# Eight PSUM banks instead of four in the projection stages of a recurrent layer

### What does this kernel compute?

```python
xn = layernorm(x)
xx = shift_by_one_token(xn) - xn
xk, xv, xr, xg = (xn + xx * tm for tm in (tm_k, tm_v, tm_r, tm_g))
r = xr @ Wr.T;  k = xk @ Wk.T;  v = xv @ Wv.T;  g = sigmoid(xg @ Wg.T)
w = exp(-exp(time_decay)); eu = exp(time_first)
# per token t and channel, a = b = 0 at first:
#   ek = exp(k[t]);  wkv[t] = (a + eu*ek*v[t]) / (b + eu*ek)
#   a = w*a + ek*v[t];  b = w*b + ek
s = layernorm(sigmoid(r) * wkv * g @ Wo.T) * ln_g + ln_b
w_t = clip(round(weight / mean(abs(weight))), -1, 1)       # ternary weight
y = x + s * silu(xn @ (w_t * scale).T + bias)
```

### What was edited?

Both matmul stages allocate eight PSUM banks of 128 x 512 float32 where they had four. Group g goes to bank g mod 8, and TensorE begins it once the eviction of group g - 8 has been done. Nothing else is changed: the instructions of every engine, their order, and the weight buffers are the same.

```diff
--- before.py
+++ after.py
@@ -186,6 +186,7 @@
                 sk += 1
 
         b = snap()
+        NBK = len(shared["ps"])
         wbf = shared["wbf"]
         mwstg = shared["mwstg"]
         mwm2 = shared["mwm2"]
@@ -295,7 +296,7 @@
                 s = specs[p]
                 t0, t1 = s["tcs"][tj]
                 ocg = h * OH + oc
-                bank = ps[g % NB]
+                bank = ps[g % NBK]
                 e.wait_ge(sem["smm"], b["smm"] + g + 1)
                 ev = s["evac"]
                 if ev in ("exp_row", "copy_row"):
@@ -371,9 +372,9 @@
                     for oc in range(OH):
                         for tj, (t0, t1) in enumerate(s["tcs"]):
                             g = GRP0[p] + h * ngh[p] + oc * ntc[p] + tj
-                            bank = ps[g % NB]
-                            if g >= NB:
-                                e.wait_ge(sem["sev"], b["sev"] + g - NB + 1)
+                            bank = ps[g % NBK]
+                            if g >= NBK:
+                                e.wait_ge(sem["sev"], b["sev"] + g - NBK + 1)
                             for ic in range(CH):
                                 mm = e.matmul(bank[:, :t1 - t0],
                                               wbf[hh % 2][:, ic,
@@ -391,7 +392,8 @@
                     quant=quant, store_ap=store_ap, bias_vec=bias_vec,
                     dst=dst, wkv_bf=wkv_bf, y_dst=y_dst, wait_y=wait_y)
 
-    def make_shared(es, tag, n_tok, want_quant, want_row, want_sig, want_g2):
+    def make_shared(es, tag, n_tok, want_quant, want_row, want_sig, want_g2,
+                    nps=8):
         ec = es.enter_context
         sh = {"es": es}
         sh["wbf"] = [ec(nc.sbuf_tensor(tag + "wbf%d" % i, [128, CH, HC], BF16))
@@ -407,7 +409,7 @@
         sh["g2st"] = ([ec(nc.sbuf_tensor(tag + "g2s%d" % i, [128, 512], BF16))
                        for i in range(2)] if want_g2 else None)
         sh["ps"] = [ec(nc.psum_tensor(tag + "ps%d" % i, [128, 512], F32))
-                    for i in range(NB)]
+                    for i in range(nps)]
         return sh
 
     es1 = contextlib.ExitStack()
@@ -686,9 +688,10 @@
         carry_a = ec(nc.sbuf_tensor("carry_a", [128, CH], F32))
         carry_b = ec(nc.sbuf_tensor("carry_b", [128, CH], F32))
         ps = [ec(nc.psum_tensor("rgo_ps%d" % i, [128, 512], F32))
-              for i in range(NB)]
+              for i in range(8)]
         blk = es.enter_context(nc.Block())
         b = snap()
+        NBK = len(ps)
         cnt_scv0 = cnt["scv"]
 
         ntc = len(TC_OWN)
```

### What does the profiler show before the change?

How to read it: one execution, slowest core, us unless ns; L and a number is a source line. 1 busy time by engine, 2 the same in 40 slices (tenths; PEclk the granted TensorE clock), 3 DMA queues, 4 the chain that set the end, 5 groups by cost and what they waited for, 6 DMA issues and landing times. The chain is left out here.

```text
span 1803.4 us, 12048 instructions; the slowest of 8 cores (1791.4 to 1803.4 us)
## 1 busy us (share of the span) xinstructions
PE 821.1 (46%) x3834; PEld 362.1 (20%) x3834; DVE 600.2 (33%) x977; ACT 465.1 (26%) x605; POOL 119.3 (7%) x190
## 2 busy tenths in 40 slices
PE   0410002402684739999903633648445346684000
PEld 0100000101242314544401211213112122231000
DVE  0069990001000000566025055452555110001844
ACT  0710002411212112122212333333433323326400
POOL 0012220000000000012100000000000110000001
PEclk9955555556796869999956767868778678897555
DMA  6013334676434362564165344364444443200067
GB/s 204 8 58 126 141 134 175 228 233 186 135 126 153 115 222 99 169 205 155 39 189 151 79 115 139 116 188 131 116 152 142 110 118 94 82 1 0 0 219 246
DMA packets 86910, 238.91 MB, mean 132 GB/s; under 512 B 11584, under 2 KB 15680, under 8 KB 84800
## 3 DMA queue, kind: packets, MB, share of 16 engines
q1 hardware_dynamic: 52128, 139.57, 26.2%
q0 software_dynamic: 20896, 76.56, 12.3%
q10 hardware_dynamic: 13824, 22.03, 3.7%
HBM read 180.44 MB, written 53.48 MB: 130 GB/s over the span
## 5 line engine op out<-in xcount | busy, mean ns | idle before, releaser
L960 PE MATMUL rgo_ps<-mov_rg,rgo_wbf 128*128 128x512 bf16 x1024 | 245.6, 405 | 273.6 <-ACT sr_sb L920 99.4
L378 PE MATMUL g1ps<-mov_kv,g1wbf 128*128 128x512 bf16 (+1 forms) x1536 | 260.7, 334 | 173.1 <-ACT g1row L307 88.2
L777 ACT ACTIVATE rgo_wbf<-rgo_mw 128x512 bf16<-128x512 f32 x192 | 119.5, 629 | 307.7 <-DMA rgo_mw<-wr 114.0
L378 PEld LDWEIGHTS g1ps<-mov_kv,g1wbf 128*128 128x128 bf16 x1536 | 131.1, 99 | 302.5 <-issue 188.3
L960 PEld LDWEIGHTS rgo_ps<-mov_rg,rgo_wbf 128*128 128x128 bf16 x1024 | 104.6, 103 | 414.5 <-issue 309.7
L960 PE MATMUL rgo_ps<-wkv_sb,rgo_wbf 128*128 128x512 bf16 x512 | 116.7, 392 | 75.1 <-DVE wkv_sb L886 40.8
L619 PE MATMUL ps_sc<-fs_a,ones 128*1 128x512 f16 x64 | 29.8, 620 | 218.1 <-ACT fs_a L607 218.1
L243 DVE CAST g1wbf<-g1mwstg 128x1024 bf16<-128x1024 f32 x32 | 22.2, 694 | 292.6 <-PE g1ps L378 117.4
L378 PE MATMUL g1ps<-xn_sb,g1wbf 128*128 128x512 bf16 x512 | 110.8, 379 | 0.7 <-DVE g1wbf L240 0.7
L307 ACT ACTIVATE g1row<-g1ps 128x512 f32<-128x512 f32 (+1 forms) x96 | 46.0, 490 | 180.0 <-PE g1ps L378 179.9
L960 PEld LDWEIGHTS rgo_ps<-wkv_sb,rgo_wbf 128*128 128x128 bf16 x512 | 51.3, 101 | 140.5 <-issue 84.2
(11 more groups left out here) (120 smaller groups left out, 893.4 us busy)
## 6 DMA issues: line engine op xcount, KB each, us to landing
fs_w<-wf SPq DMA_DIRECT2D x16, 1024.0 KB, 5.8
g1mwstg<-wk SPq DMA_DIRECT2D x32, 512.0 KB, 4.9
g1mwstg<-wv SPq DMA_DIRECT2D x32, 512.0 KB, 5.1
g1mwstg<-wf SPq DMA_DIRECT2D x32, 512.0 KB, 4.4
rgo_mw<-wr SPq DMA_DIRECT2D x64, 256.0 KB, 3.8
rgo_mw<-wg SPq DMA_DIRECT2D x64, 256.0 KB, 3.2
rgo_mw<-wo SPq DMA_DIRECT2D x64, 256.0 KB, 3.2
x_sb<-x SPq DMA_DIRECT2D x16, 576.5 KB, 15.4
```

Source lines behind the costliest of these rows:

```text
L378: mm = e.matmul(bank[:, :t1 - t0], wbf[hh % 2][:, ic, oc * 128:(oc + 1) * 128], s["mov"][:, ic, t0:t1], start=(ic == 0), stop=(ic == CH - 1))
L777: e.activation(wbf[ss % 2][:, ic, :], mwstg[jj % 2][:, :], AF.Copy).then_inc(sem["scs"], 1)
L960: mm = e.matmul(bank[:, :t1 - t0], wbf[ss % 2][:, ic, oc * 128:(oc + 1) * 128], phs[p]["mov"][:, ic, t0:t1], start=(ic == 0), stop=(ic == ...
```

### How long did it take before?

| | |
|---|---|
| median of 3 runs | 1811.52 us (1807.22 to 1812.96) |
| the profiled execution | 1804.98 us |
| its span, slowest core (spans of all: 1791.4 to 1803.4) | 1803.4 us |
| TensorE matmul busy | 821.1 us (46%) |
| VectorE busy | 600.2 us (33%) |
| ScalarE busy | 465.1 us (26%) |
| mean granted TensorE clock, slowest core | 0.731 |

### What happened to the run time?

Faster: a run takes 5.0% less time than it did.

| | before | after |
|---|---|---|
| median of 10 runs | 1808.93 us (1799.21 to 1821.13) | 1719.27 us (1710.72 to 1745.05) |
| ratio, with 95% interval | | 0.9501 (0.947 to 0.9531) |
| the profiled execution | 1804.98 us | 1710.72 us |
| its span, slowest core | 1803.4 us | 1709.2 us |

The kernel is 5.0% faster. In some executions of any kernel here the cores of one die show a lower granted clock and take longer, as in the one of 1745.05 us; the medians hold these executions, the ratios and their intervals leave them out.

A forecast was written before the change was run, and what follows sets the result against it. The prediction took TensorE to set the pace outside the first stage's stalls and ScalarE to become the chain in the second. 36 + 68 - 9 = 95 us off 1811.5 gave 1717 us, between 1690 and 1760.

The forecast's parts named there:

- four more groups in each of its stalls: Both matmul stages: TensorE does four more groups while ScalarE converts a slab of weights; no engine's work changes.
- 36 us in the first matmul stage: First stage: TensorE sets the pace outside three stalls, so the extra groups come off in full, about 36 us.
- 68 us, less 9 given back: Second stage: ScalarE's waits for TensorE between conversions go, 68 us in r, g and o; 9 us are taken off.
- The 12.7 us: First stage: four extra groups per stall, three of 512 tokens and one of 128, take 12.7 us, less at full clock.
- what ScalarE waited for TensorE: Second stage: ScalarE becomes the chain, so the gain is its waits for TensorE between conversions, together 68 us.
- 31.5 were predicted: Second stage, r: the time ScalarE waits for TensorE between conversions is gained, 31.5 us.
- 12 less 9: Second stage, g: 12.0 us of ScalarE's waits for TensorE gained, with 9 us taken off for store waits and lost slack.
- The 9 us for longer waits on g's stores: Second stage, g: in a burst more evictions wait for their staging buffers' stores; part of the 9 us taken off.
- the other reason for the 9 us: Second stage: the recurrence lanes, which ScalarE serves in order, lose slack; part of the 9 us taken off.
- In o 24 us were predicted: Second stage, o: only slabs whose evictions begin behind conversions gain, 8 of 24 waits totalling 73.2 us, so 24 us.
- The way to a slower kernel: In g, bursts make all 32 evictions wait 7.3 us for stores, about 1925 us; little chance, slower overall 0.02.

### Why was the prediction right?

The prediction was 1717 us, 95 us less than the 1811.5 of the three runs on record then; measured were 1719.27 us where the kernel before took 1808.93, 89.7 us less. It said that TensorE would do four more groups in each of its stalls, and that this is worth 36 us in the first matmul stage (k and v) and 68 us, less 9 given back, in the second (r, g and o).

**The main cause** of the 89.7 us: ScalarE converts the weights of a slab (512 output channels, in the first stage half a matrix) in one block, 29 us long in o, before it evicts. With four banks TensorE does four groups (16 matmuls into one bank each) meanwhile and then stands still, in its long stalls for 17 to 35 us; with eight banks it can do eight. In the second stage this was shown from both sides. With eight banks in the first stage and four in the second the kernel took 1781.9 us. Taking the blocks of the second stage apart, two conversions ahead of each eviction, brought that to 1733.1 us, and going from four banks to eight then changed 2.5 us, with an uncertainty of about 10 us on each run. So the depth of the bank ring is worth little by itself; it is worth what TensorE can do while the evicting engine is away. In the first stage the blocks were not taken apart. What speaks for the same cause there is that k and v, which have such blocks, became 34.7 us shorter and the ternary product, whose weights ScalarE does not convert, did not (113.0 and 113.2 us). About 11 of the 89.7 us are TensorE's own matmuls, on the slowest cores 809.7 us busy where it was 821.1, at a mean granted clock of 0.748 where it was 0.731.

**First stage, 36 us predicted.** Three stalls, in each of which four more groups (12.7 us) were to be done; k and v became 34.7 us shorter, and with eight banks in this stage alone 35.5. Right, because TensorE sets the pace there outside the stalls: work moved into a stall comes off the end in full. Per stall that is 11.4 us in k, which has two, and 11.9 us in v. The 12.7 us were slightly high, since they came from four groups of 15.63 us whose first 4 us ran at a granted clock of 0.58. At 1.00, where 128 matmuls of 512 columns took 27.79 us, the columns of these four groups, worth 52 such matmuls, would take 11.3 us by estimate.

**Second stage, 68 us less 9 given back.** The step was not to count TensorE's shorter stalls, but what ScalarE waited for TensorE, since with eight banks ScalarE becomes the chain. That held: those waits fell from 116.7 us (31.5 in r, 12.0 in g, 73.2 in o) to 45.7, or 50.4 with 4.7 us in which conversions waited for TensorE, and r, g and o together became 62.2 us shorter. TensorE's own rows would have promised more. On the slowest cores r's matmuls moved together by 63 us, from 222.4 to 159.0, but TensorE's wait between r and g grew from 20.3 to 53.7 us, because it hangs on ScalarE, which issues the loads of g's input behind its last eviction of r. And had the 45.7 us by which g's matmuls moved together been booked as a gain, the sum would have been 36 us too high: 35.8 us of them came back in the gap ahead of o. o's matmuls need the product with the gate g, and that needs ScalarE's last eviction of g to be stored, loaded and multiplied. From the start of that eviction to o's first matmul it is 40.6 us in both kernels (1425.31 to 1465.95 before, 1358.30 to 1398.87 after): eight loads of g, of which two are under way at a time, and VectorE's eight products, each of which waits for its load. Rows of after that show this chain, last eviction, the first two loads, VectorE's last product, TensorE:

```profile
1358.30 0.60 ACT L930 ACTIVATE rgo_sg<-rgo_ps 128x512 bf16<-128x512 f32 x1 [0.55 <-DMA ssg<-rgo_sg]
...
1361.21 2.29 POOL L821 DMA_DIRECT2D rgo_sgl<-ssg  x2 [61.00 <-DMA ssg<-rgo_sg]
...
1397.26 1.23 DVE L889 TENSOR_TENSOR wkv_sb<-wkv_sb,rgo_sgl 128x2048 bf16<-128x2048 bf16 x1 [2.63 <-DMA rgo_sgl<-ssg]
...
1398.87 6.48 PE L963 MATMUL rgo_ps<-wkv_sb,rgo_wbf 128*128 128x512 bf16 x22 [77.53 <-ACT rgo_wbf L780]
```

The last row puts the 77.5 us down to a conversion. A conversion did end at the same moment as VectorE's product, at 1398.49, but it belongs to the next slab; those that this matmul needs had ended at 1342.94. What it waited for is the product. A wait for several semaphores has to be read against the program.

**Terms that were off.** r gave 24.9 us where 31.5 were predicted, g 9.9 where 12 less 9 were. The prediction priced r by the waits of the slowest core, whose r took 242.7 us; the median of the cores was 236.3, and from the slowest core before to the slowest after r went from 242.7 to 212.7, or 30.0 us. The 9 us for longer waits on g's stores were not needed: those waits went from 32.9 to 35.1 us. The recurrence did lose slack, the other reason for the 9 us: VectorE's lanes waited 90.2 us for ScalarE in the second stage where they had waited 138.0. But some was left, and ScalarE waited for the recurrence nowhere. In o 24 us were predicted from a mean wait of 3.05 us; measured were 27.4, because behind each of the two blocks four whole groups are saved (behind the one read here, between TensorE's two restarts 47.0 us before and 33.2 after, 13.8 us).

So the sum came closer than its terms. r fell short by 6.6 us and g came out 6.9 us above, which cancels; that part of the closeness is luck. By parts the change brought 96.9 us in k, v, r, g and o where 95 were predicted, and some 6 us were lost again outside them (3.6 ahead of k, 1.7 ahead of r), which is within what the start of the kernel varies by from core to core (410.5 to 422.6 us).

**The way to a slower kernel**, bursts of evictions in g that each wait 7.3 us for a store, which the prediction put at 1925 us with little chance (its terms, 1717 + 201 + 9, give 1927), did not come about: the 17 waits after averaged 35.1 / 17 = 2.1 us.

The Trainium skill says in Perfetto Trace Analysis, Matmul Optimizations, that all 8 PSUM banks should be used. The runs agree for this kernel as it was, 1719.27 us against 1808.93, and bound the rule: it gave nothing in the ternary product (113.0 and 113.2 us), and where the conversions were spread in the second stage the 2.5 us that it gave lie within the noise.

What stays open: whether spread conversions can beat the block with a faster recurrence, whose lanes ScalarE waited for (31.6 us) once the conversions were spread, or with faster weight loads. Neither was tried. Nor were the blocks of the first stage spread.

### What carries over to other kernels?

A ring of buffers between a producer and a consumer has to cover the longest time that the consumer is away, not its mean time per buffer. So look in the consumer's in-order program for blocks of other work. Here either remedy took most of the stall away: in the second stage eight banks gave 62.6 us (1781.9 to 1719.3) and spreading the block gave 48.8, and the second costs no memory. They did not add up: with both the kernel took 1730.6 us. To price a remedy, take the idle time of the engine that will be the chain afterwards: here ScalarE's waits for TensorE gave 68 us and 62 came, where four groups of 15.6 us in each of TensorE's nine long stalls there would have promised 140.

### What did the runs show of the hardware?

A stall can also lower the clock at which TensorE resumes. In the kernel before, the granted clock at the end of a stall of 17.24 us and in the stretches of matmuls behind it (columns: stretch, us, PE busy and count, granted clock, DMA share, GB/s):

```profile
1557.00:1572.90 15.90, 0.00 (x0) 0.62 0.41 122
1572.97:1577.00 4.03, 4.03 (x10) 0.50 0.00 0
1577.00:1581.00 4.00, 4.00 (x18) 0.90 0.00 0
1581.00:1616.00 35.00, 35.00 (x164) 1.00 0.00 1
```

In the kernel after, around o's stall of 3.75 us, and then behind its other one, of 3.61 us:

```profile
1489.00:1492.60 3.60, 0.00 (x0) 1.00 0.21 71
1492.68:1496.70 4.02, 4.01 (x19) 1.00 0.02 4
```

```profile
1459.46:1463.50 4.04, 4.04 (x11) 0.58 0.21 65
1463.50:1467.50 4.00, 4.00 (x20) 1.00 0.40 135
```

After the long stall TensorE began at 0.50, the lower level of 1.2 GHz, and did 10 matmuls in 4 us. After the short one of 3.75 us it was still at 1.00, 2.4 GHz, and did 19; after the equally short one of 3.61 us it began at 0.58, between the levels on the mean, and did 11. The lower clock costs about 2 us a time: 128 matmuls took 29.79 us behind 17.10 us of idle time and 29.47 behind 3.61, but 27.79 behind 3.75. So a stall can cost more than its own length, and for a short one the length does not say whether it will. In the profiles of both kernels, on all eight cores, none of the 213 stretches of 4 us or more of matmuls in the two matmul stages that followed 15 us or more of idle time began at 1.00 (their first 4 us had 0.50 to 0.69), while of the 13 in the kernel after that followed 3 to 4 us of it four began at 1.00, five at 0.50 and four between. What decides it there, these runs do not show.
